# Self packs issued behind their spills, the wait for the spills moved out of the preparation, and part of the packs on ACT's queue, in an eight-core attention and expert kernel

## The chip, the cores and the metric

The kernel runs on the eight NeuronCores of one Trainium2 chip, the same program on each, with other inputs. Two cores share one of the four sequences: both compute everything up to the experts, and each writes half of the output columns. No core waits for another. The metric is the device time of the slowest core, in microseconds (us).

## What is computed

The reference is a stack of four residual layers over x (4 sequences, 512 tokens, 256 channels); the change lies in the two attention layers:

```python
x = x + _L0_xattn_ref(_layernorm(x), ctx_512, ...)
x = x + _L0_ffn_ref(_layernorm(x), ...)
x = x + _L1_xattn_ref(_layernorm(x), ctx_512, ctx_512, ...)
x = x + _L1_ffn_ref(_layernorm(x), ...)

def _L0_xattn_ref(x, cross_input, ...):      # 16 heads of 16 channels
    q, k, v = _heads(x @ Wq + bq), _heads(x @ Wk + bk), _heads(x @ Wv + bv)
    att = einsum('bhqd,bhkd->bhqk', q, k) / 4
    y = softmax(where(causal, att, -inf)) @ v
    qc = _heads(x @ Wcq + bcq)
    kc, vc = _heads(cross_input @ Wck + bck), _heads(cross_input @ Wcv + bcv)
    y = y + softmax(qc @ kc.T / 4) @ vc      # 1601 keys
    return merge(y) @ Wp + bp
```

`_L1_xattn_ref` is the cross part alone, with weights of its own. `_L0_ffn_ref` is two layers of local attention and a gated network, `_L1_ffn_ref` a mixture of eight experts. They are not touched.

## The kernel before

`first_attentions` handles the self and the cross attention of layer 0, `local_layers` follows, then `late_attention` (the cross attention of layer 1, names beginning with `last_` and `late_`), then the experts. Each of the two attention parts is a `prepare` and an `attend`, each a block with a barrier of all engines at its end.

**Preparation** (`prepare`). Layer norm, transposes, then the products for queries and keys. Each result of 128 channels (half of the heads; the halves are called 0 and 1, so `q0`, `k1`) is a *unit* of the `Splitter`: ACT, DVE, ACT and POOL turn the float32 numbers into three bfloat16 parts whose sum they are, and a DMA *spills* the three parts to DRAM (`spill`, L266). The first preparation has ten units in this order: self `q0`, `k0`, `q1`, `k1`, four chunks of the cross keys of half 0, cross `q0`, `q1`. The last has two, the late queries `q0` and `q1`; its keys were spilled long before, beside the first attention.

**Packs.** A *pack* (`pack`, L195 to L204) reads a spill back into `qpack` or `kpack`, one DMA for each of six rows of parts and for even and odd heads, 12 in all: `LEAD` is the first three rows (6 DMAs) and serves the looks, `REST` the other three (6 DMAs) and serves the scores. `setup["packs"]` is the list of packs that the preparation leaves over.

**Attention** (`attend`). Groups of four heads, one after the other; the groups of the self attention have 4 steps each, those of a cross attention 13, a step being one tile of 128 keys. The *looks* (L812, L818) compute scores of a pair of heads on PE from the leading parts, and DVE reduces them to their maximum (L758). They run ahead of the scores: 20 looks at step -1 of the first attention (8 for a self group, so number 16, counted from 0, is the first of group 2, half 1; number 32, at step 2, is the first of the cross attention), 44 at step -1 of the last (32 for a group). When a group has all its maxima, POOL splits them (L680 to L688), PE turns them into rows (L883), ACT copies these (`m_rows`, L721), and four DMAs of SP put them into `qpack` (L641, `m_in`). This job is called `("mx", n)`; it is due at step -1 for group 0, step 1 for group 1, step 3 for group 2. Then follow the scores (L841), the exponentials on ACT (L740), and the weighing of the values (L856). PE, ACT, DVE and SP each run their own list of work in order. PE waits for the `LEAD` packs of a half at its first look and for the `REST` packs and `m_in` at the first score of a group.

What SP does in each step is in the loop of `attend`:

```python
for s in range(-1, STEPS):
    for _ in range(6 if s == -1 else 2):
        if setup["packs"]:
            pack(sp, *setup["packs"].pop(0))
    if s == NT:
        setup["loads"](sp)
    ...
    for job, _ in at_step[s]:
        if job[0] == "mx":
            ...
            sp.wait_ge(*jobs.taken_at(job))
```

All DMAs before the change are issued by SP, on one queue. `setup["loads"]` brings the projection weights and biases; `turn_sums` (L614 to L622) turns the sums of a group by way of DRAM, for the reciprocals on DVE (L769).

## Time and profile before

| | |
|---|---|
| median of 3 runs | 1037.3 us (1036.94 to 1040.71) |
| profiled execution | 1039.72 us |
| its span on the slowest core (core 7) | 1038.1 us |
| spans of the eight cores | 1011.2 to 1038.1 us |
| PE busy | 794.8 us, 77% of the span |
| DVE, ACT, POOL busy | 461.0, 448.9, 175.4 us |
| DMA queue of SP | 65902 packets, 56.8 MB, 27.2% of 16 engines |

The profile is one execution on its slowest core. "First preparation" is 6 to 60 us of it, "first attention" runs from there, the last preparation is 700 to 725 us. In a row of the timeline the first number is the start, the second the length, then engine, line and operation; SPq is SP's issuing of DMAs, and the length of such a row is the time of issuing, not of the transfer. In square brackets stands how long the engine was idle before, and what released it. PEq as the releaser of the first matmul of a block is the barrier.

### The profile page before, as it was taken

The page shows a single profiled execution, that of the slowest core. Times are in us where ns is not written, and L with a number is a line of the kernel's source. Part 1 is how long each engine was busy: PE and PEld are TensorE (multiplying, and loading weights), DVE is VectorE, ACT ScalarE, POOL GpSimd, SP SyncE. Part 2 cuts the span into 40 slices and gives each one's busy share as a digit, 9 for nine tenths or more (in the row PEclk, how much of TensorE's full clock was granted, in tenths as well). Part 3 has the DMA queues.
Part 4 walks back from the last instruction along what each step waited for, and adds up shares of the span by engine and source line. Part 5 has one row for each costly group of instructions (what it writes and reads, how often), then busy time and mean ns, then how long its engine had stood idle before and what let it go on. Part 6 is the DMA issues. An engine that isn't in the chain of part 4 may idle for free. (4 is left out here: it accounts for less than half of the span.)

```text
span 1038.1 us, 15394 instructions; the slowest of 8 cores (1011.2 to 1038.1 us)
## 1 busy us (share of the span) xinstructions
PE 794.8 (77%) x4351; PEld 381.5 (37%) x4351; DVE 461.0 (44%) x832; ACT 448.9 (43%) x894; POOL 175.4 (17%) x241
## 2 busy tenths in 40 slices
PE   5448777789998864758767867673569999887998
PEld 3213322122222532335534535452112221124898
DVE  2246577667620252633343443222986775103411
ACT  1402345558788322426236247111025676772121
POOL 3311022212121032400050140012010010112200
PEclk8855699899999986989999989987558998999899
DMA  7679412811100075000000000008960033503300
GB/s 136 127 137 118 65 38 66 113 39 36 28 15 12 12 189 160 1 6 1 3 3 1 3 3 1 6 1 134 125 80 1 4 34 144 176 12 86 98 1 12
DMA packets 65982, 57.79 MB, mean 56 GB/s; under 512 B 26513, under 2 KB 56846, under 8 KB 65902
## 3 DMA queue, kind: packets, MB, share of 16 engines
q1 hardware_dynamic: 65902, 56.80, 27.2%
q8 instruction: 40, 0.66, 0.3%
q14 instruction: 40, 0.33, 0.1%
HBM read 45.19 MB, written 8.41 MB: 52 GB/s over the span
## 5 line engine op out<-in xcount | busy, mean ns | idle before, releaser
L740 ACT ACTIVATE first_prob<-first_ps 128x512 f32<-128x512 f32 (+4 forms) x272 | 143.3, 562 | 96.9 <-PE first_ps L844 49.6
L758 DVE TENSOR_REDUCE first_mx<-first_ps 128x2 f32<-128x802 f32 (+5 forms) x160 | 147.3, 954 | 80.1 <-PE first_ps L818 44.9
L740 ACT ACTIVATE last_prob<-last_ps 128x512 f32<-128x512 f32 (+1 forms) x208 | 115.9, 598 | 59.8 <-PE last_ps L841 59.2
L758 DVE TENSOR_REDUCE last_mx<-last_ps 128x2 f32<-128x802 f32 (+1 forms) x128 | 119.8, 989 | 48.5 <-PE last_ps L818 48.3
L841 PE MATMUL last_ps<-last_late_qpack,last_late_kpack 112*128 112x512 bf16 (+1 forms) x208 | 77.6, 414 | 8.2 <-ACT last_prob L740 6.2
L841 PE MATMUL first_ps<-first_cross_qpack,first_cross_kpack 112*128 112x512 bf16 (+1 forms) x208 | 73.9, 391 | 4.9 <-ACT first_prob L740 4.3
L818 PE MATMUL last_ps<-last_late_kpack,last_late_qpack 48*128 48x401 bf16 (+1 forms) x256 | 54.1, 417 | 24.1 <-DVE last_mx L758 21.6
L1662 PE MATMUL local_ps<-local_hnT,local_w 128*128 128x256 f32 (+1 forms) x192 | 52.0, 424 | 26.0 <-ACT local_gel L1418 25.2
L818 PE MATMUL first_ps<-first_cross_kpack,first_cross_qpack 48*128 48x401 bf16 (+1 forms) x256 | 45.8, 358 | 24.3 <-DVE first_beside_rest L243 10.1
L1644 PE MATMUL local_ps<-local_wqkv,local_hT 128*128 128x512 f32 x96 | 51.0, 671 | 12.1 <-DVE local_by_cos L1492 7.0
L856 PE MATMUL last_ps<-last_prob,all_late_vals 128*17 128x512 f32 (+1 forms) x416 | 59.0, 643 | 0.6 <-ACT last_sums L727 0.6
L856 PE MATMUL first_ps<-first_prob,first_cross_vals 128*17 128x512 f32 (+1 forms) x416 | 55.4, 607 | 1.7 <-ACT first_sums L727 1.7
L1662 PEld LDWEIGHTS local_ps<-local_hnT,local_w 128*128 128x128 f32 (+1 forms) x192 | 36.0, 197 | 37.7 <-issue 32.1
L841 PEld LDWEIGHTS last_ps<-last_late_qpack,last_late_kpack 112*128 112x128 bf16 (+1 forms) x208 | 17.9, 99 | 82.7 <-issue 80.2
L1591 PE MATMUL local_ps<-local_kz,local_qT 128*128 128x512 f32 (+1 forms) x64 | 37.2, 668 | 13.0 <-PEq L96 13.0
L841 PEld LDWEIGHTS first_ps<-first_cross_qpack,first_cross_kpack 112*128 112x128 bf16 (+1 forms) x208 | 18.0, 98 | 72.9 <-issue 69.6
L1529 DVE SCALAR_TENSOR_TENSOR local_hid<-local_ps,local_b,local_gel 128x256 f32<-128x256 f32 (+1 forms) x24 | 11.6, 483 | 72.9 <-ACT local_gel L1418 58.3
L1440 DVE TENSOR_REDUCE local_nmx<-local_ps 128x2 f32<-128x512 f32 (+1 forms) x32 | 19.8, 619 | 44.4 <-PE local_ps L1593 44.4
L818 PEld LDWEIGHTS last_ps<-last_late_kpack,last_late_qpack 48*128 48x128 bf16 x256 | 14.5, 97 | 67.1 <-issue 67.1
L1374 ACT ACT_TABLE_LOAD x16 | 20.5, 1283 | 42.7 <-DVE local_nmx L1440 42.7
L1374 ACT ACTIVATE local_prob<-local_ps,local_nmx 128x256 f32<-128x256 f32 (+1 forms) x64 | 27.9, 443 | 24.1 <-DVE local_nmx L1440 15.9
L818 PEld LDWEIGHTS first_ps<-first_cross_kpack,first_cross_qpack 48*128 48x128 bf16 x256 | 13.7, 94 | 59.4 <-issue 58.9
(305 smaller groups left out, 1188.2 us busy)
## 6 DMA issues: line engine op xcount, KB each, us to landing
tail_w<-in_L_ffn_W SPq DMA_DIRECT2D x8, 1024.0 KB, 8.8
first_cross_kpack<-cross_kspill SPq DMA_DIRECT2D x24, 200.1 KB, 10.9
last_late_kpack<-late_kspill SPq DMA_DIRECT2D x24, 200.1 KB, 11.3
moe_w<-in_L_ffn_W SPq DMA_DIRECT2D x8, 512.0 KB, 7.3
local_wqkv<-in_L_ffn_wqkv SPq DMA_DIRECT2D x2, 1536.0 KB, 9.1
local_w<-in_L_ffn_w SPq DMA_DIRECT2D x2, 1364.0 KB
late_kspill<-first_beside_parts SPq DMA_DIRECT2D x6, 300.8 KB, 4.7
first_rden<-first_den_spill SPq DMA_DIRECT2D x28, 64.0 KB, 2.3
```

The lines of the kernel that those rows point to most:

```text
L740: nc.scalar.activation(prob[0:rows, i % PROBS, q0:T], ps[0:rows, SCORE_BANK + i % S2_RING, q0:T], ACT.Exp, scale=SCALE).then_inc(exp_done, 1)
L758: nc.vector.tensor_reduce(mx[:, n % MAXES, two:two + NT + 1:NT, ch], jobs.two_banks(job)[:, :, 0:it.score_columns(qt, ch)[1]], AX_X, ALU.m ...
L818: ins = nc.tensor.matmul(jobs.two_banks(job)[:, odd, 0:cols], it.qpack[rows, h, qt * P:(qt + 1) * P], it.kpack[rows, h, at:at + cols], sta ...
L841: ins = nc.tensor.matmul(out[:, q0:T], it.kpack[0:ROWS, g * HG + m, at:at + rows], it.qpack[0:ROWS, g * HG + m, q0:T], start=True, stop=no ...
L856: ins = nc.tensor.matmul(ps[32 * j:32 * j + D + 1, AV_BANK, q0:T], it.vals[0:rows, kt, g * HG + j, :], prob[0:rows, (HG * s + j) % PROBS, ...
L1374: ins = nc.scalar.activation(prob[:, u % P_RING, m, c0:2 * P], ps[:, u % S_RING, m * 2 * P + c0:(m + 1) * 2 * P], ACT.Exp, bias=nmx[:, u, ...
L1440: nc.vector.tensor_reduce(nmx[:, u], ps[:, u % S_RING, :].rearrange("p (m c) -> p m c", c=2 * P)[:, :, c0:2 * P], AX_X, ALU.max, negate=Tr ...
L1529: ins = nc.vector.scalar_tensor_tensor(out=hid[0:rows, t, :], in0=bank[0:rows, 0:HTOK], scalar=b1[0:rows, layer(prev), 0, t:t + 1], in1=ge ...
L1591: nc.tensor.matmul(out, qT[:, n, w * P:(w + 1) * P], kz[:, 2 * n:2 * n + 2, (w - 1) * P + c0:(w + 1) * P], start=True, stop=False)
L1644: ins = nc.tensor.matmul(bank, hT[:, c, t * P:(t + 1) * P], wqkv[:, layer(ahead), c, part * INNER:(part + 1) * INNER], start=(c == 0), sto ...
L1662: ins = nc.tensor.matmul(bank[0:rows, 0:HTOK], w1[:, layer(prev), c, col:col + rows], hnT[:, c, :], start=(c == 0), stop=(c == CT - 1))
```

## The change

In the preparation `split` is made first, so that its buffers come first in the memory of the phase. SP no longer waits for the spills at the end; `setup["spilled"]` holds that wait, and it is called by SP at step 0 and by ACT ahead of its first exponential, since `prob` takes the place of the spilled parts. In the first preparation the `LEAD` packs of self `q0` and `k0` follow unit 2 (before: unit 3), their `REST` packs unit 3 (before: step -1 of the attention). In the last preparation ACT issues the two spills, and between them the twelve packs of `q0`; SP issues the `REST` packs of `k0` too. `attend` takes no pack from the list at step -1; a new list, `early_packs`, is worked off there, its keys by SP and its queries by ACT.

```diff
+    def all_spilled(self, engine):
+        for u in range(max(0, self.n_units - self.ring), self.n_units):
+            engine.wait_ge(*self.spilled_by(u))
...
@@ prepare
+        n_units = sum(CT * (1 + it.NCH) for it, _, fresh in attentions if fresh)
+        n_units += cross[0].NCH + CT if cross is not None else CT * len(attentions)
+        widest = max(T, KEY_CHUNK)
+        split = Splitter(nc, own, ph, n_units, widest, "first", min(n_units, PREP_RING))
...
+        setup["spilled"] = split.all_spilled
...
-                for u in range(len(units)):
+                for u in range(len(units) if cross is not None else 0):
                     split.spill(sp, u)
-                    if u == min(at_once + 2, len(units) - 1):
-                        for v in range(max(0, at_once - split.ring + 1), at_once + 1):
+                    if u in (at_once + 1, at_once + 2):
+                        for v in range(at_once + 1):
                             sp.wait_ge(*split.spilled_by(v))
                         for it, kind, c in now:
-                            pack(sp, it, kind, c, LEAD)
-                for u in range(max(0, len(units) - split.ring), len(units)):
-                    sp.wait_ge(*split.spilled_by(u))
-                first = now + [(it, "k", 0) for it in keys_stored]
+                            pack(sp, it, kind, c, LEAD if u == at_once + 1 else REST)
+                if cross is None:
+                    for it in keys_stored:
+                        pack(sp, it, "k", 0, REST)
                 then = [task for task in [(it, "k", 1) for it in keys_stored] + tasks if task not in now]
-                setup["packs"] = [(*task, REST) for task in first] + [(*task, rows) for c in range(len(then)) for task in [then[c]]
-                                                                      for rows in (LEAD, REST)]
+                setup["packs"] = [(*task, rows) for task in then for rows in (LEAD, REST)]
+                setup["early_packs"] = [task for task in setup["packs"] if task[0] is attentions[0] and cross is not None]
+                setup["packs"] = [task for task in setup["packs"] if task not in setup["early_packs"]]
...
@@ prepare, ACT
                 split.second(act, len(units) - 1, jobs.taken_at(in_order[-1]))
+                for u in range(len(units) if cross is None else 0):
+                    split.spill(act, u)
+                    if u == 0:
+                        act.wait_ge(*split.spilled_by(u))
+                        pack(act, attentions[0][0], "q", 0, LEAD)
+                        pack(act, attentions[0][0], "q", 0, REST)
...
@@ attend, SP
-                for _ in range(6 if s == -1 else 2):
+                if s == -1:
+                    for task in setup["early_packs"]:
+                        if task[1] == "k":
+                            pack(sp, *task)
+                if s == 0:
+                    setup["spilled"](sp)
+                for _ in range(2 if s >= 0 else 0):
                     if setup["packs"]:
                         pack(sp, *setup["packs"].pop(0))
...
@@ attend, ACT
+            for task in setup["early_packs"]:
+                if task[1] == "q":
+                    pack(act, *task)
             for job, who in at_step[-1]:
                 take(job)
+            setup["spilled"](act)
```

What SP issues from the first barrier of the first attention on, before the change (L203 is a pack, L641 the copies of a group's maxima; x12 is a whole pack of one half):

```order
L203 DMA first_self_qpack<-self_qspill 16x4x512 x6
L203 DMA first_self_kpack<-self_kspill 16x4x512 x6
L203 DMA first_self_qpack<-self_qspill 16x4x512 x12
L203 DMA first_self_kpack<-self_kspill 16x4x512 x12
L641 DMA first_self_qpack<-first_m_rows 16x512 x4
L203 DMA first_cross_kpack<-cross_kspill 16x4x1601 x12
L203 DMA first_cross_qpack<-cross_qspill 16x4x512 x12
L641 DMA first_self_qpack<-first_m_rows 16x512 x4
L203 DMA first_cross_qpack<-cross_qspill 16x4x512 x12
L641 DMA first_self_qpack<-first_m_rows 16x512 x4
```

And with the change, from the last spills of the preparation on (L269 is a spill, L625 the start of the attention, L664 the copies):

```order
L203 DMA first_self_qpack<-self_qspill 16x4x512 x6
L203 DMA first_self_kpack<-self_kspill 16x4x512 x6
L269 DMA cross_kspill<-first_prep_first_parts 384x1x401 x3
L269 DMA cross_kspill<-first_prep_first_parts 384x1x398
L269 DMA cross_qspill<-first_prep_first_parts 128x1536 x2
L410 UNCONDITIONAL_BRANCH
L625 UNCONDITIONAL_BRANCH
L664 DMA first_self_qpack<-first_m_rows 16x512 x4
L203 DMA first_self_qpack<-self_qspill 16x4x512 x12
L203 DMA first_self_kpack<-self_kspill 16x4x512 x12
L664 DMA first_self_qpack<-first_m_rows 16x512 x4
L203 DMA first_cross_kpack<-cross_kspill 16x4x1601 x12
```

The packs of self `q1` and `k1` have moved from before the first copies of maxima to behind them, and the cross key pack from behind the first copies to behind the second. No pack of theirs stands in ACT's list of the first attention.

What ACT has at the end of the last preparation with the change, with the semaphores it waits for:

```order
L256 ACTIVATE last_prep_first_parts<-last_prep_first_rest 128x512 [waits last_last_prep_taken_dve] x2
L269 DMA late_qspill<-last_prep_first_parts 128x1536 [waits last_first_part_c]
L203 DMA last_late_qpack<-late_qspill 16x4x512 [waits last_first_spilled0]
L203 DMA last_late_qpack<-late_qspill 16x4x512 x11
L269 DMA late_qspill<-last_prep_first_parts 128x1536 [waits last_first_part_c]
```

Before, ACT's list ended with the activations, and SP issued both spills and the six `LEAD` packs ahead of the barrier.

## Rows read from the trace of the kernel before

**Rows 1.** The page's first line.

```profile
span 1038.1 us, 15394 instructions; the slowest of 8 cores (1011.2 to 1038.1 us)
```

**Rows 2.** Timeline of SP's queue in the first preparation: start us, us, engine line op.

```profile
27.91 0.33 SPq L266 DMA_DIRECT2D self_kspill<-first_prep_first_parts  x1
...
36.86 3.39 SPq L203 DMA_DIRECT2D first_self_qpack<-self_qspill  x6
...
47.61 1.99 SPq L266 DMA_DIRECT2D cross_qspill<-first_prep_first_parts  x2
```

**Rows 3.** Timeline of PE and ACT in the first attention, columns as in rows 2.

```profile
60.09 0.59 PE L896 MATMUL first_ps<-all_onesb,all_sum_rows 128*128 128x128 bf16 x4 [20.83 <-PEq L401]
...
73.71 0.60 ACT L721 ACTIVATE first_m_rows<-first_ps 128x512 bf16<-128x512 f32 x1
...
79.56 0.29 PE L818 MATMUL first_ps<-first_self_kpack,first_self_qpack 48*128 48x128 bf16 x2
...
83.36 0.63 PE L841 MATMUL first_ps<-first_self_qpack,first_self_kpack 112*128 112x512 bf16 x1
...
100.17 0.60 ACT L721 ACTIVATE first_m_rows<-first_ps 128x512 bf16<-128x512 f32 x1
...
105.91 0.52 PE L818 MATMUL first_ps<-first_cross_kpack,first_cross_qpack 48*128 48x401 bf16 x4 [2.96 <-DMA first_cross_qpack<-cross_qspill]
```

**Rows 4.** Timeline of SP's queue in the first attention.

```profile
77.19 2.44 SPq L641 DMA_DIRECT2D first_self_qpack<-first_m_rows  x4
79.67 5.78 SPq L203 DMA_DIRECT2D first_cross_kpack<-cross_kspill  x12
...
103.25 5.70 SPq L203 DMA_DIRECT2D first_cross_qpack<-cross_qspill  x12
```

**Rows 5.** Windows: us, busy (x) of PE PEld DVE ACT POOL, PEclk, DMA share, GB/s.

```profile
79.70:106.00 26.30, 21.12 (x120) 9.05 (x118) 14.43 (x20) 6.97 (x16) 3.93 (x15) 0.62 1.02 125
702.00:719.00 17.00, 8.36 (x27) 4.60 (x25) 5.11 (x6) 4.89 (x7) 5.38 (x8) 0.80 0.98 129
...
728.00:767.00 39.00, 20.59 (x94) 5.55 (x94) 36.08 (x41) 1.88 (x2) 1.34 (x5) 0.50 1.00 127
```

**Rows 6.** DMA issues from 25 to 120 us: count, KB each, median us to landing.

```profile
first_cross_kpack<-cross_kspill SPq DMA_DIRECT2D x12, 200.1 KB, 11.0
...
first_self_kpack<-self_kspill SPq DMA_DIRECT2D x24, 64.0 KB, 2.4
first_cross_qpack<-cross_qspill SPq DMA_DIRECT2D x24, 64.0 KB, 11.6
...
self_kspill<-first_prep_first_parts SPq DMA_DIRECT2D x2, 384.0 KB, 3.3
```

**Rows 7.** Timeline, first attention: the turn of the first sums.

```profile
130.41 2.38 SPq L614 DMA_DIRECT2D first_den<-first_sums  x4
...
135.99 0.24 DVE L769 RECIPROCAL first_den<-first_den 128x16 f32<-128x16 f32 x1
```

**Rows 8.** Timeline of SP, PE and DVE in the last preparation and attention.

```profile
705.94 0.66 SPq L957 DMA_DIRECT2D last_late_kpack<-last_late_kpack  x1
...
719.01 1.46 SPq L266 DMA_DIRECT2D late_qspill<-last_prep_first_parts  x2
...
722.08 6.32 SPq L203 DMA_DIRECT2D last_late_qpack<-late_qspill  x12
...
725.58 0.59 PE L896 MATMUL last_ps<-all_onesb,all_sum_rows 128*128 128x128 bf16 x4 [9.24 <-PEq L401]
...
727.00 0.85 PE L818 MATMUL last_ps<-last_late_kpack,last_late_qpack 48*128 48x401 bf16 x4 [0.83 <-DMA last_late_qpack<-late_qspill]
...
761.73 2.42 SPq L641 DMA_DIRECT2D last_late_qpack<-last_m_rows  x4
...
769.72 0.61 PE L841 MATMUL last_ps<-last_late_qpack,last_late_kpack 112*128 112x512 bf16 x1
...
797.92 0.22 DVE L765 TENSOR_REDUCE last_mxc<-last_mx 128x16 f32<-128x64 f32 x1
```

More of the change, by code:

```diff
@@ L214, with __init__ @@
 class Splitter:
-    def __init__(self, nc, ph, sems, units, name, ring=SPLIT_RING):
-        self.nc, self.units, self.ring = nc, units, ring
-        widest = max(n for _, _, _, n, _ in units)
+    def __init__(self, nc, ph, sems, n_units, widest, name, ring=SPLIT_RING):
+        self.nc, self.n_units, self.units, self.ring = nc, n_units, None, ring
         self.parts = ph.sb(f"{name}_parts", [P, self.ring, 3, widest], BF16)
@@ L398, in prepare @@
         jobs = Jobs(ph, order, list(range(8)), ps, f"{ph.name}_prep")
-        split = Splitter(nc, own, ph, units, "first", min(len(units), PREP_RING))
+        setup["spilled"] = split.all_spilled
+        assert len(units) == n_units
+        split.units = units
         with nc.Block(no_gpsimd_drain=True) as block:
@@ L583, in attend @@
     if units:
-        split = Splitter(nc, ph, ph, units, "beside")
+        split = Splitter(nc, ph, ph, len(units), max(u[3] for u in units), "beside")
+        split.units = units
     for n in range(NGR):
```

## The prediction

> **What bounds the kernel now.** I read the page's head first: the slowest core spans 1038.1 us [rows 1], and that execution took 1039.7 us, 2.4 above the median of 1037.3. The diff touches only the two places where a preparation hands over to an attention, so next I read the timelines there. The reader should see one thing in each.
>
> In the first preparation PE has nothing left after about 39 us: the attention's first matmul, at 60.09, stands 20.83 us behind the barrier [rows 3]. SP has issued the last spill by 49.6 (47.61 + 1.99) [rows 2] and then waits for it. That is the wait the change goes for: ten microseconds on the path, since every engine passes the barrier with SP.
>
> In the attention SP then issues self packs without a stop until 77.1 us, only then the four copies of the first maxima, and from 79.67 the twelve cross key packs [rows 4]. PE and DVE walk through the looks meanwhile; ACT turns the first maxima into rows at 73.71, the look that opens the second half of the self heads (number 16 of the stream, `g == 2`) is made at 79.56, the first score at 83.36, the second rows of maxima at 100.17, and the first cross look (number 32) at 105.91, after 2.96 us of waiting for a cross query pack [rows 3]. **So the cross packs are already the last thing to arrive there.** They start at 79.67, and from then on the DMA engines are full, 1.02 of their share at 125 GB/s [rows 5].
>
> **The change, part by part.** What counts is the order in which SP issues. The new list `early_packs` compares `task[0]`, an attention, with `attentions[0]`, a tuple of three, so it stays empty, and SP's order shows that none of the 24 packs of self `q1` and `k1` goes out at step -1, on either queue. SP issues nothing at step -1 but the maxima of group 0. `q1` goes at step 0, `k1` at step 1, and the cross packs at steps 2 and 3, which on SP lie behind the maxima of group 1, taken by ACT only in step 1.
>
> *The start of the first attention.* SP waits for the spills of `q0` and `k0`; the second is issued at 27.91 [rows 2] and lands 3.3 us later [rows 6], at 31.2. From there SP has 31 issues before the barrier (12 packs, 1 spill, 12 packs, 6 spills). Eighteen such issues took 36.86 to 49.60, 0.71 us each [rows 2]; twelve packs in the attention took 5.70 us, 0.475 each [rows 4]. That gives 53 and 46 us for the end. I take 51, nearer to the slow rate, as it was measured in this stretch. The attention starts 9.1 us earlier; bounds 7 and 14.
>
> *Look 16.* Counted from the start (60.09 to 73.71 + 0.60), ACT has the rows 14.2 us after it: 65.2. Then SP issues the four copies (2.44), twelve packs of `q1` (5.70) and the first six of `k1` (2.85), 76.2, and the last lands 2.4 later [rows 4, 6]: 78.6, against 70.5 for its turn on PE (19.5 after the start). PE stands for 8 us. From look 16 to the first score is 3.8 us: 82.4, only 1.0 us before today's 83.36. Most of the gain is gone here. That SP waits for all spills at step 0 costs next to nothing: what is queued from 31 us on (24 packs of 64 KB, 8 spills of at most 384 KB [rows 6]) is under 4.8 MB, at 125 GB/s landed by 69 at the latest, and SP comes there at 67.7.
>
> *Look 32.* From the first score to the second rows of maxima is 17.4 us (83.36 to 100.77): 99.8. Four copies, 102.3. Only now come the cross packs: twelve of keys, 200.1 KB each, and six of queries, 64 KB each [rows 6], 2.85 MB. At 125 to 127 GB/s [rows 5] that is 22.5 us and a landing; today, with a little of the self packs still queued ahead, 79.67 to 105.91, 26.2. I take 25 and get **127.3 for the first cross look, 21.4 us after today's**. Bounds: 46 + 51.3 + 22.5 = 119.8, and 53 + 51.3 + 26.2 = 130.5, so +13.9 to +24.6. PE works in order, nothing behind this look passes it, and ACT and DVE have only what PE made before. Nothing later waits for a fixed time, so I let all of it reach the end.
>
> *SP later in the self steps.* The second half of the cross queries, twelve packs in 5.70 us, was issued at 103.25, before the maxima of group 2 [rows 4]. Now it lies behind them, ahead of the loads of the projection and of the turn of the first sums. SP began that turn at 130.41 and DVE took the reciprocals at 135.99 without idling [rows 7]. With 5.7 us more, DVE waits up to 4.6 us in the midst of its looks. I take 4; bounds 0 and 4.6.
>
> *The last attention.* ACT now issues the spill of `q0`, waits for it, issues twelve packs and then the spill of `q1`, all before the barrier. Today SP issues only six of these packs before it: 722.08, barrier, first matmul 725.58, first look 727.00 [rows 8]. Six more packs and a spill are 2.8 + 0.4 = 3.2 us; since the first look had stood 0.8 us for a pack, 2.5 us reach it. On top of that SP issues the second six of `k0` from 706.6 (705.94 + 0.66), 1.23 MB, on DMA engines that are full until 719 [rows 5]. This moves the end of the backlog to about 729. The spill waits behind none of it in one case (landed at 722.1, as today; +2.5 in all) and behind all of it in the other (landed at 732; +12.5). No row shows how transfers of two queues share the engines; I take the middle, **+7.5**. This start is followed by 42.7 us of looks at DVE's pace up to the first score at 769.72 [rows 8], so the delay stays, and the packs that came earlier win nothing: no score waited for them.
> The Trainium skill, "DMA: Bandwidth & Descriptors", section "Queues, rings and completion order", says that each DMA engine alternates between the queues that have work, a packet at a time, so ACT's spill would overtake most of SP's backlog. By that rule the spill would take about twice its 3 us, this term would be an estimated +5.5, and the time 2 us lower; no run here has two such queues busy yet.
>
> The `k1` and `q1` packs of the last attention go out from about 764, behind the copies of 761.73. They need some 25 us like those above, 789, and their first look comes right after the reduction at 797.92 [rows 8]: 8 us to spare, cost nothing. If that cover went (a slower queue), it would be a stall like the one of look 32.
>
> **Sum:** 21.4 + 4 + 7.5 = 32.9 us on this execution's 1039.7, or 1037.3 + 33 = **1070 us** on the median. Bounds 13.9 + 0 + 2.5 = 16.4 and 24.6 + 4.6 + 12.5 = 41.7: 1054 and 1079. TensorE's granted clock was 0.50 (1.2 GHz) in the stretch after the present idle time, 0.62 over the cross packs' stretch [rows 5]; a standstill of 25 us in that place may keep it low for longer in the steps that follow. I widen the top by 5: 1084.
>
> **Rivals.**
> *A, the standstill is short* (1043 to 1054). PE would reach look 32 later than I think, or the transfers run faster when nothing else is queued. For it: before look 32 PE now stands only 2.96 us for a transfer [rows 3], so the packs' lead is short but enough. Against it: 125 and 127 GB/s in two separate full stretches [rows 5]. It needs look 32 within 10 us of today's.
> *B, the gain stays* (faster, about 1031). The first attention starts 9 us earlier, the last 2.5 later, and no stall follows: 1037.3 - 9.1 + 2.5. Place: look 16 and look 32. It decides as soon as `q1`, `k1` land within 19.5 us of the start and the cross packs within 46, as today. This is the change as its words put it, the self packs on both queues at once. Against it: SP's order; the packs stand behind maxima that come only 14 and 49 us after the start.
> *C, the change moves nothing that counts* (1032 to 1042): the gain at the start and the loss in the last attention cancel, with a stall of a few us at look 16 and none later. Against it the same rows.
> *D, more than summed* (above 1084): a low clock for tens of microseconds after the standstill, or `k1` late in the last attention as well.
>
> **Chances.** Forecast 0.79; A 0.08; B 0.03; C 0.04; D 0.06. What a measurement of this kernel can tell from no change is about 0.5%, 5.2 us; so faster 0.04 (B and a part of C), same 0.03, slower 0.93. The range takes the forecast's own bounds with its top: 1054 to 1084.
>
> **What would show it.** Right: L896's counterpart near 51 us; PE idle some 8 us at the first look on `q1`/`k1`; cross packs issued from about 102; PE idle over 20 us at the first cross look, released by a cross query pack; twelve packs and two spills on ACT's queue before the last barrier, and the first late look 5 to 10 us later after its preparation's start. Wrong: self `q1` packs before the first maxima's copies, a wait under 10 us at the first cross look, or a total below 1050.

## The result, and the profile after

| | before | with the change |
|---|---|---|
| median of the runs beside each other | 1037.6 us (4 runs, 1036.9 to 1040.7) | 1080.9 us (4 runs, 1078.4 to 1081.7) |
| ratio, 95% interval | | 1.0407 (1.0379 to 1.0435) |
| profiled execution and its span | 1039.7, 1038.1 us | 1081.7, 1080.1 us |

The change makes the kernel 43.3 us slower. The forecast was 1070 us, from 1054 to 1084; the time lies inside, 11 us above the forecast. The rows of the kernel with the change are of its slowest core, 3; those of before were of core 7. Some executions are slow, with the cores of one die at a lower clock; the times and ratios of the experiments are of the others, and of the profiles that of e4 and, narrowly, that of before are of slow ones. The experiments ran in three sets, in which the kernel before took 1038.5 (e1, e2, e3, e5), 1037.6 (e4, e6, e7, e8) and 1036.3 us (e6b, e9, e10, e11), so times are compared within a set. A ratio can differ a little from that of the two medians given.

The timeline of SP's queue (start us, us, engine line op), first preparation and first attention, is to be held against [rows 2, 4]:

```profile
28.11 0.33 SPq L269 DMA_DIRECT2D self_kspill<-first_prep_first_parts  x1
...
31.07 2.66 SPq L203 DMA_DIRECT2D first_self_qpack<-self_qspill  x6
...
49.33 1.48 SPq L269 DMA_DIRECT2D cross_qspill<-first_prep_first_parts  x2
65.57 2.45 SPq L664 DMA_DIRECT2D first_self_qpack<-first_m_rows  x4
68.49 5.48 SPq L203 DMA_DIRECT2D first_self_qpack<-self_qspill  x12
74.01 5.55 SPq L203 DMA_DIRECT2D first_self_kpack<-self_kspill  x12
99.77 2.37 SPq L664 DMA_DIRECT2D first_self_qpack<-first_m_rows  x4
102.18 5.70 SPq L203 DMA_DIRECT2D first_cross_kpack<-cross_kspill  x12
107.93 5.55 SPq L203 DMA_DIRECT2D first_cross_qpack<-cross_qspill  x12
...
158.63 2.38 SPq L631 DMA_DIRECT2D first_den<-first_sums  x4
```

And what PE waited for in that stretch, from its waits between 35 and 200 us (us in total, times, longest us):

```profile
PE first_ps L845 <- DMA first_cross_qpack<-cross_qspill: 23.8, 1, 23.8
PE first_ps L923 <- PEq L410: 11.4, 1, 11.4
PE first_ps L845 <- DMA first_self_kpack<-self_kspill: 8.7, 1, 8.7
PE first_ps L845 <- DVE first_mx L785: 8.3, 16, 1.9
```

SP has nothing to issue from 50.8 to 65.6, while 24 packs whose spills have long been issued stand behind the copies of the first maxima. They go out from 68.49; PE, which is ready for look 16 at 70.7 (79.35 - 8.68, rows below), stands 8.7 us. The cross packs went out at 79.67 before [rows 4] and go out at 102.18 now, behind the second copies, and PE stands 23.8 us. Three places of PE's timeline:

```profile
51.28 0.59 PE L923 MATMUL first_ps<-all_onesb,all_sum_rows 128*128 128x128 bf16 x4 [11.43 <-PEq L410]
...
79.35 0.29 PE L845 MATMUL first_ps<-first_self_kpack,first_self_qpack 48*128 48x128 bf16 x2 [8.68 <-DMA first_self_kpack<-self_kspill]
...
82.29 0.63 PE L868 MATMUL first_ps<-first_self_qpack,first_self_kpack 112*128 112x512 bf16 x1
...
127.39 0.85 PE L845 MATMUL first_ps<-first_cross_kpack,first_cross_qpack 48*128 48x401 bf16 x4 [23.76 <-DMA first_cross_qpack<-cross_qspill]
```

Windows ahead of and during the standstill (us, busy of PE PEld DVE ACT POOL, PEclk, DMA share, GB/s):

```profile
79.70:102.00 22.30, 21.02 (x110) 8.79 (x112) 12.67 (x17) 6.59 (x15) 1.31 (x5) 0.50 0.03 9
103.50:127.00 23.50, 0.14 (x2) 0.00 (x0) 0.00 (x0) 0.38 (x1) 0.78 (x4) 0.50 1.05 132
```

This is the fault of look 32 in two rows. For 22 us the compute engines work and the DMA engines do next to nothing (9 GB/s); then for 23.5 us the DMA engines are full and the compute engines stand. Before, both lay in one window [rows 5].

The last preparation, ACT's timeline and SP's, against [rows 8]:

```profile
747.13 0.35 ACTq L269 DMA_DIRECT2D late_qspill<-last_prep_first_parts  x1
758.47 5.55 ACTq L203 DMA_DIRECT2D last_late_qpack<-late_qspill  x12
764.10 0.39 ACTq L269 DMA_DIRECT2D late_qspill<-last_prep_first_parts  x1
```

```profile
728.34 0.40 SPq L415 DMA_DIRECT2D last_prep_late_wq<-in_L_xattn_Wq  x1
...
734.75 9.23 SPq L203 DMA_DIRECT2D last_late_kpack<-late_kspill  x6
```

ACT issues the spill of `q0` at 747.13 and can't read it back until 758.47: 11.3 us for one spill, which before took 3.1 with its issue (719.01 to 722.08 [rows 8]); in the median of the cores it is 11.4 against 2.4. The barrier follows at 764.5, the first late look at 765.49.

To see where the time lies on every core, I took the same points out of the timelines of all eight. These are medians over the cores, in us. "Rest of first attention" is from the first cross look to ACT's copy of its last sums; "late look" is counted from the first load of the last preparation.

| kernel | first matmul of first attention | first score | first cross look | end of first attention | rest of first attention | late look |
|---|---|---|---|---|---|---|
| before | 60.4 | 83.7 | 105.6 | 351.9 | 247.1 | 26.2 |
| the change | 50.7 | 82.2 | 127.1 | 381.0 | 253.7 | 37.3 |
| e1, last part alone | 59.1 | 82.4 | 104.7 | 352.3 | 248.0 | 37.0 |
| e2, first part alone | 50.9 | 82.0 | 126.2 | 381.0 | 253.1 | 26.7 |
| e5, cross packs earlier | 50.9 | 82.1 | 102.9 | 352.1 | 247.4 | 26.1 |
| e3, early list filled | 50.0 | 73.6 | 92.5 | 336.1 | 243.4 | 38.5 |
| e4, filled, last as before | 50.3 | 73.8 | 93.5 | 338.2 | 244.4 | 26.2 |
| e11, e4 once more | 50.2 | 73.5 | 93.5 | 337.9 | 244.8 | 26.2 |
| e10, as e4, all on SP | 50.8 | 74.0 | 93.9 | 340.8 | 246.3 | 26.5 |
| e6, 90 matmuls while waiting | 50.0 | 80.7 | 125.8 | 378.9 | 253.7 | 26.2 |
| e6b, 120 matmuls | 50.0 | 80.8 | 127.3 | 377.5 | 251.0 | 26.4 |
| e9, `q1` packs behind the sums | 50.3 | 81.0 | 124.5 | 375.1 | 249.0 | 26.2 |
| e7, late `k0` packs later | 59.9 | 83.2 | 104.9 | 354.0 | 250.1 | 28.3 |
| e8, spills on SP's queue | 59.4 | 82.6 | 104.8 | 354.3 | 249.6 | 35.8 |

From before to the change the end of the first attention moves by 29.1 us and the late look by 11.1. The local layers between take 345.8 us in both, late look to first late score 42.7 in both. From there to the last sums it is 163.1 before and 167.6 after, but single cores lie between 163 and 172 before and 164 and 176 after; that part I can't attribute. The column "rest" scatters too: its single cores lie between 239 and 251 before and between 249 and 260 with the change, so a difference of 2 us between two of its medians is not clear by itself.

### The profile page after: what moved, and what is told of

Same layout as the page of the kernel before. It is cut to its first block and busy times, and to the rows that moved or that the text cites. A ratio compares the mean times of both kernels' runs of the same rounds, so it can differ in the third digit from the quotient of the medians.

```text
span 1080.1 us, 15406 instructions; the slowest of 8 cores (1056.1 to 1080.1 us)
## 1 busy us (share of the span) xinstructions
PE 810.8 (75%) x4351; PEld 382.6 (35%) x4351; DVE 460.9 (43%) x832; ACT 449.5 (42%) x894; POOL 175.6 (16%) x241
## 5 line engine op out<-in xcount | busy, mean ns | idle before, releaser
L785 DVE TENSOR_REDUCE first_mx<-first_ps 128x2 f32<-128x802 f32 (+5 forms) x160 | 147.4, 953 | 105.6 <-PE first_ps L845 72.3
L868 PE MATMUL last_ps<-last_late_qpack,last_late_kpack 112*128 112x512 bf16 (+1 forms) x208 | 78.0, 416 | 10.6 <-ACT last_prob L767 6.5
L845 PE MATMUL first_ps<-first_cross_kpack,first_cross_qpack 48*128 48x401 bf16 (+1 forms) x256 | 48.0, 378 | 44.3 <-DMA first_cross_qpack<-cross_qspill 23.8
L1689 PE MATMUL local_ps<-local_hnT,local_w 128*128 128x256 f32 (+1 forms) x192 | 53.8, 435 | 26.7 <-ACT local_gel L1445 25.8
L1671 PE MATMUL local_ps<-local_wqkv,local_hT 128*128 128x512 f32 x96 | 49.6, 654 | 12.1 <-DVE local_by_cos L1519 7.0
L1618 PE MATMUL local_ps<-local_kz,local_qT 128*128 128x512 f32 (+1 forms) x64 | 40.0, 716 | 10.2 <-PEq L96 10.2
L1556 DVE SCALAR_TENSOR_TENSOR local_hid<-local_ps,local_b,local_gel 128x256 f32<-128x256 f32 (+1 forms) x24 | 11.6, 482 | 75.2 <-ACT local_gel L1445 58.9
```

The costliest lines, as they stand in the source:

```text
L785: nc.vector.tensor_reduce(mx[:, n % MAXES, two:two + NT + 1:NT, ch], jobs.two_banks(job)[:, :, 0:it.score_columns(qt, ch)[1]], AX_X, ALU.m ...
L845: ins = nc.tensor.matmul(jobs.two_banks(job)[:, odd, 0:cols], it.qpack[rows, h, qt * P:(qt + 1) * P], it.kpack[rows, h, at:at + cols], sta ...
L868: ins = nc.tensor.matmul(out[:, q0:T], it.kpack[0:ROWS, g * HG + m, at:at + rows], it.qpack[0:ROWS, g * HG + m, q0:T], start=True, stop=no ...
L1556: ins = nc.vector.scalar_tensor_tensor(out=hid[0:rows, t, :], in0=bank[0:rows, 0:HTOK], scalar=b1[0:rows, layer(prev), 0, t:t + 1], in1=ge ...
L1618: nc.tensor.matmul(out, qT[:, n, w * P:(w + 1) * P], kz[:, 2 * n:2 * n + 2, (w - 1) * P + c0:(w + 1) * P], start=True, stop=False)
L1671: ins = nc.tensor.matmul(bank, hT[:, c, t * P:(t + 1) * P], wqkv[:, layer(ahead), c, part * INNER:(part + 1) * INNER], start=(c == 0), sto ...
```

## The experiments

All edits are of the changed kernel.

### e1 and e2: each part alone

e1 has the first preparation, its wait and its packs as before, e2 the last:

```diff
 e1
-                for u in range(len(units) if cross is not None else 0):
-                    split.spill(sp, u)
-                    if u in (at_once + 1, at_once + 2):
...
+                if cross is not None:
+                    for u in range(len(units)):
+                        split.spill(sp, u)
+                        if u == min(at_once + 2, len(units) - 1):
...
+                    split.all_spilled(sp)
...
+                if cross is not None:
+                    setup["packs"] = [(*task, REST) for task in now] + setup["packs"]
+                setup["at_start"] = 6 if cross is not None else 0
...
-                for _ in range(2 if s >= 0 else 0):
+                for _ in range(2 if s >= 0 else setup["at_start"]):
 e2
-                if cross is None:
-                    for it in keys_stored:
-                        pack(sp, it, "k", 0, REST)
+                if cross is None:
+                    for u in range(len(units)):
+                        split.spill(sp, u)
...
+                    split.all_spilled(sp)
...
+                if cross is None:
+                    setup["packs"] = [(*task, REST) for task in now + [(it, "k", 0) for it in keys_stored]] + setup["packs"]
+                setup["at_start"] = 0 if cross is not None else 6
...
-                for u in range(len(units) if cross is None else 0):
+                for u in range(len(units) if False else 0):
                     split.spill(act, u)
```

> The part of the change in the last preparation alone (ACT issues the spills of q0 and q1 and the twelve packs of q0, SP the REST packs of k0 early, no pack at step -1); the first attention's order as before. Theory: q0's spill shares the DMA engines with SP's backlog, so it lands 11 us after its issue as in the changed kernel, and the first late look comes 37 us after the preparation's start instead of 26.8: about 1037.6 + 10 = 1048 us, up to 1.0 per cent over the kernel before. Rival (the whole loss is in the first attention and the last part only shows what the first leaves): within 3 us of the kernel before.

> The part in the first preparation and attention alone; the last preparation as before. Theory: the first attention ends 31 us later as in the changed kernel (352.1 to 382.9 on core 7), so about 1068 us; PE stands 8.7 us at look 16 and about 24 at the first cross look. Rival (the parts interact): a time that with e1 does not add up to the 43 us of the whole change within 5.

e1 took 1051.8 us, ratio 1.0149 (1.0105 to 1.0192); e2 1066.8 us, 1.0285 (1.0228 to 1.0342). The two excesses, 1.49 and 2.85%, sum to 4.3%, the whole change has 4.07%: the parts add. e2 is as expected; e1 lost more than the 1.0% expected, though its late look, 37.0, came where it was expected. Each leaves its mark in one place of the table: e2 ends the first attention 29.1 us late and is on time in the last; e1 the other way round, with 10.8 us at the late look.

### e3, e4, e11: the early list filled

The comparison is mended, so that the packs of self `q1` and `k1` go out at step -1, the first on ACT's queue, the second on SP's, each behind its own spill. e3 keeps the last part of the change; e4 and e11 are one kernel, with the last part as before (edit of e2), measured in two sets.

```diff
-                setup["early_packs"] = [task for task in setup["packs"] if task[0] is attentions[0] and cross is not None]
+                setup["early_packs"] = [task for task in setup["packs"] if task[0] is attentions[0][0] and cross is not None]
+                setup["q1_spilled"], setup["k1_spilled"] = split.spilled_by(2), split.spilled_by(3)
...
                         if task[1] == "k":
+                            sp.wait_ge(*setup["k1_spilled"])
                             pack(sp, *task)
...
                 if task[1] == "q":
+                    act.wait_ge(*setup["q1_spilled"])
                     pack(act, *task)
```

> The changed kernel with the comparison in early_packs mended, so that self k1 goes out on SP and self q1 on ACT at step -1 (each behind a wait for its spill), which also moves the cross packs back to steps 0, 1 and 2. Theory (the loss of the first attention is wholly that of late packs): no stand at look 16, the first cross look at 93 to 97 us instead of 127, first attention 9 to 11 us shorter than before the change; with the last part's 10 us on top about 1038 us, the same as before. Rival (giving up the wait for the spills costs something by itself, by DMA traffic that runs into the attention): the first cross look later than 105 us and 1048 or more.

> As e3 with the last preparation as before the change. Theory: the 9 to 11 us of the first attention remain and nothing is lost later: 1026 to 1029 us, 0.9 to 1.1 per cent faster than the kernel before. Rival (DMA traffic of the spills running into the attention): no gain.

> The kernel of e4 again, since its comparison was wide (0.9741 to 0.9931): the kernel before less the first attention's 12 to 14 us: a ratio of 0.985 to 0.991.

e3 took 1036.8 us, ratio 1.0003 (0.9976 to 1.0029); e4 0.9836 (0.9741 to 0.9931), too wide to tell a size, which is why it was run again; **e11 took 1025.7 us, ratio 0.9897 (0.987 to 0.9924)**, 10.6 us less than the 1036.3 of before beside it. In e3 the first attention ends 15.8 us earlier than before and the late look comes 12.3 later: the two parts cancel. The time of e3 is the expected one by luck, as both parts are larger than expected (9 to 11 us gained, 10 lost). One index turns the first part from 29 us lost into a gain of 14 to 16. The waits for the two spills had to come with it, as the change as it stands has none at step -1 for the packs that it meant to issue there. SP's queue and ACT's in e11, from its timelines:

```profile
50.62 7.24 SPq L203 DMA_DIRECT2D first_self_kpack<-self_kspill  x12
64.89 2.46 SPq L675 DMA_DIRECT2D first_self_qpack<-first_m_rows  x4
67.82 5.63 SPq L203 DMA_DIRECT2D first_cross_kpack<-cross_kspill  x12
73.49 5.55 SPq L203 DMA_DIRECT2D first_cross_qpack<-cross_qspill  x12
```

```profile
50.64 7.25 ACTq L203 DMA_DIRECT2D first_self_qpack<-self_qspill  x12
```

The gap of SP between 50.8 and 65.6 in the change is here filled with the self packs, so the cross packs, due in the steps after, go out at 67.8 in place of 102.2. The first cross look comes at 93.5, 12.1 us before that of the kernel before.

### e5: the cross packs alone go earlier

e2, with SP taking six packs of the list in step 1 in place of two: `k1` and the first halves of the cross keys and queries, all ahead of the second maxima. The self packs stay late.

```diff
-                for _ in range(2 if s >= 0 else setup["at_start"]):
+                for _ in range({0: 2, 1: 6}.get(s, 2) if s >= 0 and setup["at_start"] == 0 else 2 if s >= 0 else setup["at_start"]):
```

> As e2, but at step 1 SP issues k1 and then the cross k0 and q0 packs too, ahead of the maxima of group 1, and the second cross queries at step 2. Look 16 is as late as in e2. Theory (look 32 is the expensive stand): cross packs from about 80 us, first cross look at about 105 instead of 127, and the loads of the projection again ahead of the first sums: about 1037 us. Rival (look 16's stand is what costs, or the low clock comes from it): over 1050.

1038.8 us, ratio 1.0006 (0.9982 to 1.003): against e2's 1.0285 this order gives back all. The two stalls come apart here, in PE's timeline:

```profile
78.37 0.29 PE L854 MATMUL first_ps<-first_self_kpack,first_self_qpack 48*128 48x128 bf16 x2 [9.06 <-DMA first_self_kpack<-self_kspill]
...
102.68 0.52 PE L854 MATMUL first_ps<-first_cross_kpack,first_cross_qpack 48*128 48x401 bf16 x4 [1.85 <-DMA first_cross_qpack<-cross_qspill]
```

The stall of look 16 is as in the change (9.06 here); that of look 32 falls from 23.8 to 1.85. The rest of the first attention is back at 247.4 too. So the stall of look 32, with what follows from it, is the 28 to 29 us of the first part, and the stall of look 16 is what eats its gain: first score 82.1 here, 73.8 in e4.

### e10: all early packs on SP's queue

e4, with the twelve packs of `q1` on SP too.

```diff
                     for task in setup["early_packs"]:
-                        if task[1] == "k":
-                            pack(sp, *task)
+                        sp.wait_ge(*setup["q1_spilled"])
+                        sp.wait_ge(*setup["k1_spilled"])
+                        pack(sp, *task)
```

> As e4, but all 24 packs of self q1 and k1 at step -1 are issued by SP, none by ACT. Theory: they are issued from 50 to 62 us, ahead of the first maxima at 64.5, and look 16 comes at 70, so ACT's queue adds nothing: first score at 73 to 75 us and the same time as e4 within 3 us. Rival (ACT's help is part of the gain): the first score 3 us or more later.

1028.2 us, ratio 0.9926 (0.9899 to 0.9953), beside e11's 1025.7 and 0.9897. SP has them issued by 62.5, before the first maxima (64.5), and the first score is at 74.0 (e11: 73.5). What counts is the place in the order. The first attention ends 2.9 us later than in e11, and the times differ by 2.5, but the two intervals overlap; whether the second queue is worth these 3 us is open. The Trainium skill, "DMA: Bandwidth & Descriptors", section "Issuing engines are not separate DMA queues", says that issuing from several engines saves only the time of issuing. The first scores agree: the 24 packs take 12.2 us to issue here and 7.3 on two queues, and the score comes 0.5 later.

### e6, e6b: TensorE kept busy through the standstill

e2, with matmuls whose results nobody reads, ahead of the wait for the first cross packs. That is extra work; the output is the same.

```diff
+                if name == "first" and n == NG and (first, qt, ch) == (0, 0, 0):
+                    jobs.bank_free(pe, job)
+                    stay_warm(nc, jobs.bank(job), k, 90)
                 if g in (0, NG // 2) and (first, qt, ch) == (0, 0, 0):
```

> As e2 with 90 matmuls of 128 columns on PE ahead of the wait at the first cross look, which keep it busy while it would stand; their results are overwritten and the computation is the same. Theory A (part of the 9.8 us that the first attention loses after the first cross look is TensorE's low granted clock, 0.61 to 0.81 from 130 to 210 us against 0.87 to 1.00 before): the clock from 130 us on is near 1.00 and the time 3 to 6 us under e2. Theory B (all of it is SP's late turn of the first sums): the same as e2 within 2 us.

> As e6 with 120 matmuls instead of 90, since the 90 ended 6.5 us before the packs came and the clock had fallen again (0.66 from 127 to 150 us, as without them). Theory A (low clock): the clock from 127 to 150 us is over 0.80 and the first attention's rest 3 us or more shorter than in e2 (253). Theory B (SP's late turn): clock up, the rest within 1 us of e2.

e6 tells nothing of the clock: the 90 matmuls end at 119.6, the packs come at 126.1, and in core 0 the granted clock is back at 0.66 from 127 to 150 us. e6b has 120 of them. Core 5 of e2 and of e6b, in the same windows (columns as above):

```profile
104.00:127.00 23.00, 1.37 (x8) 0.50 (x8) 1.22 (x2) 0.38 (x1) 0.00 (x0) 0.50 1.00 121
127.00:150.00 23.00, 19.45 (x110) 7.83 (x109) 13.81 (x16) 8.58 (x21) 0.00 (x0) 0.65 0.18 41
```

```profile
104.00:127.00 23.00, 23.00 (x208) 22.97 (x206) 0.00 (x0) 0.00 (x0) 0.00 (x0) 1.00 1.03 131
127.00:150.00 23.00, 17.43 (x136) 7.10 (x134) 17.31 (x19) 9.65 (x24) 0.00 (x0) 1.00 0.22 55
```

The clock behind the standstill is 1.00 (2.4 GHz) in place of 0.65 in this core, and DVE gets 19 instructions done in place of 16. The median of the rest of the first attention becomes only 2.1 us shorter (253.1 to 251.0), and the whole is no faster: 1067.4 us, ratio 1.0314 (1.0274 to 1.0354), against e2's 1.0285. e6: 1072.4 us, 1.0271 (1.0167 to 1.0374). But the median hides two groups of cores:

| core | 0 | 1 | 2 | 3 | 4 | 5 | 6 | 7 |
|---|---|---|---|---|---|---|---|---|
| e6b, clock from 127 to 150 us | 0.78 | 1.00 | 0.80 | 0.70 | 0.78 | 1.00 | 0.89 | 1.00 |
| e6b, rest | 252.7 | 250.0 | 252.0 | 258.0 | 251.9 | 248.4 | 250.1 | 247.2 |
| e2, rest | 251.1 | 253.7 | 259.1 | 253.3 | 253.0 | 256.5 | 252.0 | 249.5 |

Only three cores got the full clock. Their rest is 248.4 in the median, against 253.7 for the same cores in e2, and they are the three shortest of the execution (1048.9 to 1052.3 us). The other five have 252.0, against 253.0. The time is that of the slowest core, 3, whose clock was 0.70. So a full clock over these 23 us is worth about 5 us to the core that has it (2 to 8 in the three), as theory A has it, and e6b is no faster because not every core has that clock. The two executions are of different sets, and three cores are few, so the size is rough.

### e9: the `q1` cross packs behind the turn of the sums

e2, with nothing of the list taken in steps 4 to 7, so that the 5.7 us of issuing lie behind the turn of the first sums.

```diff
-                for _ in range(2 if s >= 0 else setup["at_start"]):
+                for _ in range(({4: 0, 5: 0, 6: 0, 7: 0}.get(s, 2) if s >= 0 else 0) if setup["at_start"] == 0 else 2 if s >= 0 else setup["at_start"]):
```

> As e2, with the packs of the second half of the cross queries at step 8 instead of step 4, so behind the loads of the projection and the turn of the first sums on SP. Theory (SP's late turn of the first sums takes what is lost behind the first cross look): from the first cross look to the end of the first attention 247 to 249 us, as before the change, instead of 253 to 254: about 5 us under e2. Rival (the low clock takes it): 252 us or more.

1061.1 us, ratio 1.024 (1.0208 to 1.0272) against 1.0285 of e2, whose interval overlaps; the rest of the first attention falls from 253.1 to 249.0. The two traces are of different sets, but e4 and e11, one kernel in two sets, differ there by only 0.4. DVE's wait for the first sums, from its waits between 127 and 175 us in core 3, in e2 and here:

```profile
DVE first_den L805 <- DMA first_den<-first_sums: 6.1, 1, 6.1
```

```profile
DVE first_den L805 <- DMA first_den<-first_sums: 1.0, 1, 1.0
```

In the median of the cores it is 6.2 us in e2 and 0.4 in e9 (before: 0). So 4.1 of the 6 us by which this part grew (247.1 to 253.1) come from SP's late turn of the sums, by a wait that passes on to the looks queued behind it on DVE. Some 2 us remain, no more than the scatter.

### e7, e8: why the late spill takes 11 us

Both have the first part as before. In e7 the six `REST` packs of `k0` are issued at step -1 of the last attention, behind the barrier; ACT's work is that of the change. In e8 they stay early, but the spills and the `q0` packs are SP's, as in the kernel before (ACT issues nothing).

```diff
 e7
-                if cross is None:
-                    for it in keys_stored:
-                        pack(sp, it, "k", 0, REST)
...
+                if cross is None:
+                    setup["packs"] = [(it, "k", 0, REST) for it in keys_stored] + setup["packs"]
+                setup["at_start"] = 6 if cross is not None else 1
 e8
                 if cross is None:
                     for it in keys_stored:
                         pack(sp, it, "k", 0, REST)
...
+                    for u in range(len(units)):
+                        split.spill(sp, u)
...
-                for u in range(len(units) if cross is None else 0):
+                for u in range(len(units) if False else 0):
                     split.spill(act, u)
```

> As e1, but the REST packs of k0 go out at step -1 of the last attention and not in its preparation. Theory (the spill waited for SP's backlog): q0's spill lands 3 to 4 us after its issue, and the first late look comes about 29 us after the preparation's start: 1037.6 + 2.5 = 1040 us. Rival (ACT's queue is slow by itself): the spill still takes 8 us or more and the time stays near e1.

> As e1, but the spills and q0's LEAD packs are on SP's queue as before the change, behind the early REST packs of k0. Theory (both queues share the engines, so that the queue matters little against the backlog): the spill lands 10 to 13 us after its issue, and the first late look comes 34 to 37 us after the preparation's start, near e1. Rival (two queues cost by themselves): the spill lands within 5 us.

ACT's timeline in e7, core 5:

```profile
716.76 0.35 ACTq L269 DMA_DIRECT2D late_qspill<-last_prep_first_parts  x1
719.19 5.55 ACTq L203 DMA_DIRECT2D last_late_qpack<-late_qspill  x12
```

SP's in e8, core 5:

```profile
705.16 9.42 SPq L203 DMA_DIRECT2D last_late_kpack<-late_kspill  x6
717.55 1.44 SPq L269 DMA_DIRECT2D late_qspill<-last_prep_first_parts  x2
729.15 5.76 SPq L203 DMA_DIRECT2D last_late_qpack<-late_qspill  x12
```

Issue of the spill to issue of the packs: 2.4 us without the six packs of `k0` queued ahead, 11.6 with them on the same queue, 11.3 with them on the other (the change); in the medians of the cores 2.4, 12.4 and 11.4. **The backlog decides, not the queue.** What the DMA engines moved in the change between 747 and 755 us, in which ACT's spill is issued and waited for, and between 755 and 759 (core 3; q1 is SP's queue, q10 ACT's; packets, MB, share of 16 engines):

```profile
q1 hardware_dynamic: 399, 1.02, 105.0%
```

```profile
q10 hardware_dynamic: 144, 0.39, 36.6%
q1 hardware_dynamic: 52, 0.11, 20.8%
```

For 8 us no packet of the spill starts; in the eight cores its first packet starts 6.0 to 9.2 us after the issue, in e7 0.8 to 0.9. So the bytes themselves wait for the bulk queued ahead on the other queue; it is not that they move and only their completion comes late. The late look comes at 28.3 us in e7, 35.8 in e8. e7's 28.3 is 2.1 more than before: the six more packs and the spill that ACT issues ahead of the barrier, 2.5 in the prediction. e7 took 1046.4 us beside 1037.6 of the kernel before, ratio 1.0092 (1.0045 to 1.0138). Expected were 2.5 us more than before, and the late look accounts for 2.1 of the 8.8; another 2.1 us stand at the end of the first attention, where e7 is as before (e8, which is so too, has 2.4 there), so they are no effect of the edit. The rest of it is open. Of e8, which gave no ratio, the profiled execution took 1057.5 us.

## Why the prediction held, and where its terms were off

**The cause held.** The early list is empty, and with it the packs stand in the wrong place of SP's order. e3 and e11 fill it, and 29 us of loss turn into a gain; e5 moves the cross packs alone and finds the loss in look 32.

**Start of the first attention.** Taken at 51, measured 51.28. SP made its 31 issues from 31.07 to 50.81, 0.64 us each, between the two rates that the prediction weighed (0.71 and 0.475).

**Look 16.** Forecast: 78.6, a stand of 8 us, first score at 82.4. Measured: 79.35, 8.68 and 82.29.

**Look 32.** Forecast: cross packs from 102.3, look at 127.3, +21.4. Measured: 102.18 and 127.39; +21.5 in the medians. The price of 25 us from the issue of the packs to the look (25.2 measured) was chosen between 22.5 at the full rate and 26.2 of before. Rival A, a short standstill, is thereby out. B, the gain stays, is out here too. e4 and e11 show that it was the right picture of the first part as worded: e11 is 10.6 us below before, B's gain at the start was 9.1. For the whole change as worded B's 1031 was wrong all the same: e3 took as long as before, since the last part costs 12.3 and not 2.5. C needed the two parts to cancel with the list empty; they add. D, above 1084, needed a low clock for tens of microseconds. It was there. The windows of the first 23 and the next 60 us behind the first cross look, before (core 7) and with the change (core 3), columns as above:

```profile
105.90:128.90 23.00, 18.81 (x110) 7.86 (x111) 14.85 (x16) 8.10 (x19) 0.00 (x0) 0.67 0.38 59
128.90:188.90 60.00, 48.65 (x336) 16.31 (x334) 43.71 (x52) 30.23 (x68) 14.73 (x20) 0.93 0.32 61
```

```profile
127.40:150.40 23.00, 19.49 (x108) 7.43 (x109) 14.94 (x16) 8.10 (x19) 0.00 (x0) 0.59 0.16 35
150.40:210.40 60.00, 48.14 (x301) 15.46 (x300) 38.34 (x46) 24.76 (x58) 13.37 (x18) 0.74 0.24 58
```

In the first 23 us the clock was low before too (0.67); the difference is in the 60 us that follow, 0.93 and 0.74 (medians of the cores 0.93 and 0.80). Among the change's cores the rest is 259.6 us in the one with the lowest clock there (0.65, core 2) and 248.9 in the one with the highest (0.94, core 1). So the clock goes with as much as 10 us between cores, but the median of the rest grew by only 6.6 in all, and D's total didn't come.

**SP later in the self steps: mis-sized.** Forecast 4 us, with a bound of 4.6. The rest of the first attention grew by 6.6. The bound took DVE's wait from the packs' 5.7 us alone, counted against the slack of before, 1.1 us. In the trace SP came to that turn at 158.63, 31.2 us behind the first cross look, against 24.5 before [rows 3, 7], so it lost 6.7 us and not 5.7. DVE's wait was 4.3 in this core, but 5.5 in the median of the cores and 6.2 in e2. e9 takes the packs away from there and gets 4.1 back. What is left, some 2 us, may be the low clock, which the prediction had left to the range. e6b doesn't measure that: it raised the clock over the 23 us in which it was low before too.

**The last preparation: mis-sized.** Forecast +7.5, the middle between 2.5 and 12.5; measured +11.1, near the upper bound, which let the spill wait behind all of SP's backlog. No row could tell this beforehand. The estimate from the rule of the Trainium skill (the DMA engines take turns between queues, a packet at a time), +5.5 in all, would have been further off: the trace does not agree with it as I used it, since a spill on ACT's queue took 11.3 us, as long as one behind the same backlog on SP's queue (11.6), and not twice its 3. The Trainium skill says in the same section, "Queues, rings and completion order" of "DMA: Bandwidth & Descriptors", that the write of a DMA's completion lands only after the earlier writes of that DMA engine, on whichever queue. That would fit the two times, but it is not what held the spill up here: no packet of the spill's data starts in the 8 us in which SP's 399 run. What keeps them from starting is not shown.

**The late `k1` and `q1` packs** cost nothing, as forecast: late look to first score 42.7 to 42.8 us in all kernels, and no wait for a pack among PE's waits there in the change (core 3); the only DMAs that it waits for are copies of maxima.

**The sum.** 21.4 + 4 + 7.5 = 32.9 forecast, with bounds of 1054 and 1079 us; the 1080.9 lie in the range only by the 5 us that were added at its top for a low clock, and that is in part luck. Measured 21.5 + 6.6 + 11.1 = 39.2 in these three places (the end of the first attention as a whole moved by 29.1), and 43.3 in the time. The last 4 us lie behind the first late score (163.1 to 167.6), where the cores differ among themselves by more than that, and no experiment separated them. The same reckoning, the difference of the times less what the end of the first attention and the late look moved, leaves 3 us for the change and between -1 and +5 for the other kernels with a ratio (e6, whose interval is wide, and e4 aside), with the old last part as with the new one: a remainder of this size can't be laid on either part.

## What to carry to other kernels

Where an engine issues DMAs and waits in one list, read its timeline for gaps: 15 us in which SP issued nothing (50.8 to 65.6) while packs that were ready stood behind a wait pushed everything after them, and cost 29 us. A pack placed behind a wait inherits that wait, so look at everything the list moves with it and not at the pack's first reader only. And ahead of a short transfer on which a barrier depends, keep the DMA engines free of bulk that nobody needs yet; here another queue didn't help it past them.

## What the runs showed of the hardware that was not expected

A DMA's issue can take far longer than the usual 0.4 us. In the last preparation of the change the first six DMAs of `k0` took 2.79 us of SP's time, and the second six, at 734.75 directly behind two large copies, 9.23 (row above). Two of these six took 2.7 and 4.6 us, the four after them 0.4 each, and so in every core (2.7 to 2.8 and 4.4 to 4.8); as the last four had still more queued ahead of them, the amount queued alone doesn't explain it. SP's rows between:

```profile
729.29 2.79 SPq L203 DMA_DIRECT2D last_late_kpack<-late_kspill  x6
733.31 0.71 SPq L983 DMA_DIRECT2D last_late_kpack<-last_late_kpack  x1
734.06 0.65 SPq L984 DMA_DIRECT2D last_late_kpack<-last_late_kpack  x1
```

A DMA on another engine's queue can wait for the first queue's bulk with no packet moved: 8 us in the change, 0.8 us in e7.

And 120 matmuls that nobody reads, run through the standstill, left TensorE's granted clock behind it at 1.00 in three of eight cores and at 0.70 to 0.89 in the others. The slowest core decides, so what three cores gained, about 5 us, shows nowhere in the time.
